# Vision tower on one core: the order of steps inside a pair of attention units

**Profiler page.** How to read it: one execution, slowest core, us unless ns; L and a number is a source line. 1 busy time by engine, 2 the same in 40 slices (tenths; PEclk the granted TensorE clock), 3 DMA queues, 4 the chain that set the end, 5 groups by cost and what they waited for, 6 DMA issues and landing times.

```text
span 2657.7 us, 35685 instructions
## 1 busy us (share of the span) xinstructions
PE 2016.8 (76%) x12440; PEld 1851.9 (70%) x12440; DVE 1135.4 (43%) x3201; ACT 801.1 (30%) x1907; POOL 727.2 (27%) x1831
## 2 busy tenths in 40 slices
PE   7984888868388767778777789966777967778991
PEld 7983777768267666668666788855666866778891
DVE  2531434443344434444445543434444444454436
ACT  1221332223122233233333234422332333324440
POOL 3561412220553421125212220044211611131003
PEclk8795555579555577678877699987767988769995
DMA  3094000035000000001000036630000100004651
GB/s 100 17 286 143 1 12 8 14 94 167 23 15 1 25 9 1 1 13 34 12 1 11 11 124 199 195 98 11 1 1 13 45 1 1 11 11 157 200 165 42
DMA packets 77414, 151.03 MB, mean 57 GB/s; under 512 B 6345, under 2 KB 56627, under 8 KB 77142
## 3 DMA queue, kind: packets, MB, share of 16 engines
q1 hardware_dynamic: 70902, 136.49, 16.3%
q0 software_dynamic: 6336, 12.26, 1.6%
HBM read 108.67 MB, written 41.05 MB: 56 GB/s over the span
## 4 chain that ended last, share of the span: by engine, by line
PE 45%; DVE 21%; issue 18%; ACT 5%; POOL 5%; DMA 3%; SPq 2%; DVEq 0%; POOLq 0%; ACTq 0%
PE ps_proj L1009 8%; PE ps_o L1064 7%; PE ps_proj L1084 6%; DVE prob L1426 5%; DVE negmax L1425 5%; PE ps_score L1042 4%; PE ps_score L1155 4%; PE ps_pt L983 3%; DVE prob L1423 3%; PE ps_proj L1138 3%; PE ps_proj L1022 2%; ACT prob L1246 2%; PE ps_proj L936 2%; DMA w_in<-w_all_dram 2%; SPq L812 2%
## 5 line engine op out<-in xcount | busy, mean ns | idle before, releaser
L1321 POOL TENSOR_SCALAR tmp<-rs,var 111x1 f32<-111x1 f32 x462 | 168.1, 364 | 1218.5 <-DVE rs L1397 1187.2
L983 PE MATMUL ps_pt<-const,prob 111*111 111x111 f32 x924 | 208.6, 352 | 161.8 <-ACT probt L1251 161.2
L1246 ACT ACTIVATE prob<-prob 111x333 f32<-111x333 f32 x308 | 148.0, 481 | 591.2 <-DVE prob L1426 591.2
L1155 PE MATMUL ps_score<-w,hid 128*112 128x192 f32 (+2 forms) x1680 | 309.0, 336 | 10.6 <-DVE x L1700 6.2
L983 PEld LDWEIGHTS ps_pt<-const,prob 111*111 111x111 f32 x924 | 176.6, 252 | 185.0 <-ACT prob L1246 176.2
L1155 PEld LDWEIGHTS ps_score<-w,hid 128*112 128x112 f32 (+2 forms) x1680 | 280.3, 182 | 13.2 <-DVE x L1700 7.5
L1064 PEld LDWEIGHTS ps_o<-v,probt 111*111 111x111 f32 x1584 | 250.2, 251 | 3.3 <-issue 2.6
L1064 PE MATMUL ps_o<-v,probt 111*111 111x65 f32 (+1 forms) x1584 | 247.7, 316 | 0.0
L1262 ACT ACTIVATE hid<-ps_proj 128x224 f32<-128x224 f32 (+2 forms) x360 | 134.1, 382 | 262.9 <-PE ps_proj L1138 262.8
L1309 POOL DMA_INDIRECT tin<-rows_out,idx x66 | 67.2, 1018 | 495.1 <-issue 385.0
L1084 PE MATMUL ps_proj<-wo,ot 128*111 128x192 f32 (+1 forms) x616 | 165.3, 427 | 25.9 <-ACT ot L1230 13.8
(11 more groups left out here) (214 smaller groups left out, 4444.9 us busy)
## 6 DMA issues: line engine op xcount, KB each, us to landing
w_in<-w_all_dram SPq DMA_DIRECT2D x66, 768.0 KB, 4.4
w<-w_all_dram SPq DMA_DIRECT2D x50, 576.0 KB, 5.0
rows_in<-w_lo SPq DMA_DIRECT2D x1, 12320.0 KB, 62.6
rows_out<-w_lo SPq DMA_DIRECT2D x1, 9240.0 KB, 85.7
tin<-rows_in SPq DMA_DIRECT2D x36, 224.0 KB
rows_out<-tout SPq DMA_DIRECT2D x36, 168.0 KB
patch<-patches_dram SPq DMA_DIRECT2D x11, 333.0 KB, 3.0
wo<-wo_all_dram SPq DMA_DIRECT2D x6, 576.0 KB, 3.9
```

The lines of the kernel that those rows point to most:

```text
L983: last = pe.transpose(ps_pt[0:TG, i * TG:(i + 1) * TG], prob[:, n % 4, i, :], ident)
L1155: last = pe.matmul(bank[0:n, 0:C], hid[:, i % 2, m, at:at + n], w2[:, slot, m, :], start=(m == 0), stop=(m == FC - 1))
L1246: act.activation(prob[:, at, :, :], prob[:, at, :, :], ACT.Exp).then_inc(prob_ready, 1)
L1321: link(pool.tensor_scalar(t, r, r, v, ALU.mult, ALU.mult))
```

**Old kernel.**

| what | before |
|---|---|
| median of 3 runs | 2679.45 us (2669.82 to 2680.93) |
| profiled execution, its own time | 2659.68 us |
| span in the profile | 2657.7 us |
| TensorE matmul busy | 2016.8 us (76%) |
| VectorE busy | 1135.4 us (43%) |
| ScalarE busy | 801.1 us (30%) |
| GpSimd busy | 727.2 us (27%) |
| mean granted TensorE clock | 0.752 |
| chain that ended last | PE 45%, DVE 21%, issue 18%, ACT 5%, POOL 5% |

**Task.**

```python
h = tok(x)                                     # patches @ W + b + pos, with a class token
h = layernorm(h + attn0(h))                    # stage NEIGH: scores less 0.2 x their 3x3 neighbours
h = layernorm(h + ffn0(h))                     # stage CAUSAL attention, then a top-2 mixture of experts
h = layernorm(h + attn1(h))                    # stage DIAG: no token attends to itself
h = layernorm(h + ffn1(h))                     # 4 T5 layers, each: attention with a bias, then an FFN
# every attention, 12 heads:
q, k, v = split_heads(norm(h) @ w_qkv)
y = softmax(q @ k.T * scale + mask_or_bias) @ v
h = h + y @ w_out
```

**Patch.** Within an iteration the exponentials of the new pair move behind both turns of the pair ahead: the first stands ahead of PV, the second at the end of the iteration. So step E now names one unit and not a pair. The fillers are no longer dealt out evenly: each group has six slots, three for each of its two iterations (behind the first PT, behind the second PT, behind PV), and att_fill names the slot of each step. Where up to two row turns A stood one after the other, at most one now stands in a half group. One A moves from the second group of a block to the first, and the QK projections of the next block, before half and half in the second and third group, are now a third and two thirds. The NEIGH stage and the FFN stages keep their order. Each engine executes the same instructions as before in another order.

```diff
--- before.py
+++ after.py
@@ -222,55 +222,62 @@
     return out
 
 
+COMB_AT = {0: ((3, 0), (4, 2)), 1: ((5, 1), (6, 5)), 2: ((7, 3),), 3: ((8, 1),), 4: ((9, 1),), 5: ((10, 1),)}
+
+
 def att_fill(a, g, last_stage, follower):
 
     s = ATTS[a]
     ffn_next = follower[0] == "ffn"
-    fill = []
-    if last_stage in COMBINED and g < G:
-        for c in (3 + 2 * g, 4 + 2 * g):
-            if c < G:
-                fill.append(("prev", ("COMB", c)))
-                if c + GAT_RING < G:
-                    fill.append(("prev", ("GAT", c + GAT_RING)))
+    slots = [[] for _ in range(6)]
+    if 2 <= g:
+        slots[0].append(("OT", g - 2, s.vparts - 1))
     if g < G:
         b = BLOCK_OF[g]
         i = g - BLOCKS[b][0]
         if b + 1 < NB:
             g0, n = BLOCKS[b + 1]
+            if i == 0:
+                slots[3].append(("A", g0))
             if i == 1:
-                fill += [("A", x) for x in range(g0 + 2, g0 + n)]
-                fill += [("QK", b + 1, j) for j in range(s.qk // 2)]
-            elif i == 2:
-                fill += [("QK", b + 1, j) for j in range(s.qk // 2, s.qk)]
+                for k, x in zip((0, 3), range(g0 + 1, g0 + n)):
+                    slots[k].append(("A", x))
+            if i:
+                sixth = s.qk // 6
+                for k, slot in enumerate((4, 5) if i == 1 else (1, 2, 4, 5)):
+                    first = (k if i == 1 else k + 2) * sixth
+                    slots[slot] += [("QK", b + 1, j) for j in range(first, first + sixth)]
+    if g + 1 < G:
+        for j in range(s.vparts):
+            slots[(1, 4)[j]].append(("V", g + 1, j))
     if 2 <= g:
-        fill.insert(0, ("OT", g - 2, s.vparts - 1))
-    if g + 1 < G:
-        fill += [("V", g + 1, j) for j in range(s.vparts)]
-    if 2 <= g:
-        fill.append(("Y", g - 2))
+        slots[2].append(("Y", g - 2))
+    if last_stage in COMBINED and g < G:
+        for c, k in COMB_AT.get(g, ()):
+            slots[k].append(("prev", ("COMB", c)))
+            if c + GAT_RING < G:
+                slots[k].append(("prev", ("GAT", c + GAT_RING)))
     if a == DIAG and g >= 3:
-        fill.append(("N2", g - 3))
+        slots[4].append(("N2", g - 3))
     if ffn_next and 3 <= g < G:
-        fill.append(("next", ("A", g - 3)))
+        slots[3].append(("next", ("A", g - 3)))
         if follower[1] in SPARSE and g >= 4:
-            fill.append(("next", ("L", g - 4)))
+            slots[2].append(("next", ("L", g - 4)))
             if g >= 5:
-                fill.append(("next", ("CNT", g - 5)))
-    if g < G and i == 0 and b + 1 < NB:
-        fill += [("A", x) for x in range(g0, min(g0 + 2, g0 + n))]
+                slots[5].append(("next", ("CNT", g - 5)))
     if not ffn_next and g == G - 1:
-        fill += [("next", ("A", x)) for x in range(3)]
+        for x in range(3):
+            slots[1 + x].append(("next", ("A", x)))
     if not ffn_next and g == G:
-        fill += [("next", x) for x in first_block(follower[1])]
+        slots[3] += [("next", x) for x in first_block(follower[1])]
     r = LOAD0[follower]
     if a == DIAG:
-        fill += {2: [("W1", r)], 9: [("W1", r + 1)], 10: [("W1", r + 2)]}.get(g, [])
+        slots[5] += {2: [("W1", r)], 9: [("W1", r + 1)], 10: [("W1", r + 2)]}.get(g, [])
     elif g == (2 if a == CAUSAL else 9):
-        fill.append(("W1", r))
+        slots[5].append(("W1", r))
     if s.t5 and 1 <= g:
-        fill.append(("OT", g - 1, 0))
-    return fill
+        slots[5].append(("OT", g - 1, 0))
+    return slots
 
 
 def att_order(a, last_stage, follower):
@@ -280,29 +287,23 @@
     for n in range(pairs + 2):
         g, p = divmod(n, 2)
         if p == 0:
-            fill = att_fill(a, g, last_stage, follower)
-            count, given, gap = len(fill), 0, 0
-        steps = []
+            slots = att_fill(a, g, last_stage, follower)
         if n < pairs:
-            steps += [("S", g, p), ("E", g, p)]
-        if 1 <= n <= pairs:
-            h, q = divmod(n - 1, 2)
-            steps += [("PT", h, 2 * q), ("PT", h, 2 * q + 1)]
+            out.append(("S", g, p))
+        for k in range(2):
+            if 1 <= n <= pairs:
+                h, q = divmod(n - 1, 2)
+                out.append(("PT", h, 2 * q + k))
+            out += slots[3 * p + k]
+        if n < pairs:
+            out.append(("E", g, 2 * p))
         if n >= 2:
-            steps.append(("PV", *divmod(n - 2, 2)))
-        for x in steps:
-            out.append(x)
-            if x[0] == "S":
-                continue
-            gap += 1
-            upto = min(-(-count * gap // 8), count)
-            out += fill[given:upto]
-            given = max(given, upto)
-        if p == 1:
-            out += fill[given:]
-            given = count
+            out.append(("PV", *divmod(n - 2, 2)))
+        out += slots[3 * p + 2]
+        if n < pairs:
+            out.append(("E", g, 2 * p + 1))
     last = ATTS[a].vparts - 1
-    out += fill[given:] + [("OT", G - 1, last), ("Y", G - 1)]
+    out += [("OT", G - 1, last), ("Y", G - 1)]
     if a == DIAG:
         out += [("N2", g) for g in range(G) if ("N2", g) not in out]
     return out
@@ -1234,16 +1235,14 @@
                 elif kind == "E":
                     _, g, u = step
                     a = st[1]
-                    for e in range(1 if a == NEIGH else 2):
-                        v = u if a == NEIGH else 2 * u + e
-                        n = SCORE[(st, "S", g, u) if a == NEIGH else (st, "S", g, u, e)]
-
-                        if ATTS[a].t5:
-                            act.wait_ge(shifted, unit(a - T5, g, v) + 1)
-                        else:
-                            act.wait_ge(score_taken[n % 2], n // 2 + 1)
-                        at = unit(a, g, v) % 4
-                        act.activation(prob[:, at, :, :], prob[:, at, :, :], ACT.Exp).then_inc(prob_ready, 1)
+                    n = SCORE[(st, "S", g, u) if a == NEIGH else (st, "S", g, u // 2, u % 2)]
+
+                    if ATTS[a].t5:
+                        act.wait_ge(shifted, unit(a - T5, g, u) + 1)
+                    else:
+                        act.wait_ge(score_taken[n % 2], n // 2 + 1)
+                    at = unit(a, g, u) % 4
+                    act.activation(prob[:, at, :, :], prob[:, at, :, :], ACT.Exp).then_inc(prob_ready, 1)
                 elif kind == "PT":
                     _, g, u = step
                     n = unit(st[1], g, u)
```

**After the run.** The changed kernel takes 2383.59 us, the median of 4 runs (2382.17 to 2395.08), beside 2674.64 us for the kernel before (4 runs). The profiled execution of the kernel before was 15 us under that median, so the two profiles differ by 277 us and not by 291.

A forecast was written before the change was run, and what follows sets the result against it. TensorE was taken to set the pace, stopping for ScalarE. Reachable stops of 4 x 32.7 = 131 us, 26 diagonal and about 10 causal made 167 us; some 60 per cent, 100 us, was counted on, predicting 2575 us, range 2490 to 2655.

The forecast's parts named there:

- Copies behind exponentials stop TensorE: Six later attention stages: ScalarE's copies queue behind exponentials awaiting shifted scores; TensorE stands 2.78 us before a second turn.
- No instruction is removed, so TensorE's own work stays: Whole kernel: the change only reorders instructions, so TensorE's own work was taken as unchanged.
- I count on some 60 per cent, 100 us: Six attention stages: 100 us of the reachable 167 us gained; part of the stops turn into other waits.
- 32.7 us per T5 stage: One T5 stage: stops of 9.2, 8.2 and 6.3 us behind ScalarE's copies and 9.0 us behind row turns.
- 167 us in all within reach: Six attention stages: 131 us from four T5 stages, 26 from the diagonal and about 10 from the causal stage.
- in the T5 stages instead of 131: Four T5 stages: reachable stops estimated at 4 x 32.7 = 131 us.
- in DIAG instead of 26: Diagonal attention stage: 26.0 us of stops behind the probability copy alone.
- the 10 us: Causal attention stage: about 10 us estimated as reachable.
- 9.2 + 8.2 + 6.3 = 23.7 us: One T5 stage: TensorE's stops behind ScalarE's copies, 9.2, 8.2 and 6.3 us.
- Single row turns save the 9.0 us of waits for them: One T5 stage: row turns stood in twos and threes, now singly; 9.0 us of stops behind them counted as reachable.
- The way to the other side, a second exponential that comes too late: Pair's end, behind fillers' copies: next second turn waits 1 us longer in 132 pairs, giving 2810 us; slower 0.06.

**Why the forecast had the right cause and missed the size.**

The forecast was 2575 us, in a range of 2490 to 2655; the kernel took 2383.59 us. The main cause of the gain is the one it named: ScalarE's copies stood behind exponentials that waited for scores. With the exponentials moved behind the copies and nothing else changed, the kernel took 2334.46 us beside 2677.05 us, a gain of 343 us, more than the 291 us of the whole change. The forecast counted on 100 us. In the six attention stages where the change acts 273.0 us went: 179.6 us of stops, in which TensorE ran no matmul, and 93.3 us of matmul time. The first was set too low, the second at nothing.

- *Copies behind exponentials stop TensorE: right.* Before, a copy of turned probabilities that TensorE had handed over by 1087.84 us began at 1090.90, behind an exponential that ended at 1090.67 and a copy of OT queued behind the same exponential, and TensorE stood for 2.78 us. After, a second turn of this kind waits 0.15 us. The Trainium skill's page "Perfetto Trace Analysis", section "Tensor Engine Instruction (MATMUL, LD_WEIGHTS)", calls ScalarE's queue strict FIFO; the trace agrees, since both copies left that queue only behind the exponential.
- *"No instruction is removed, so TensorE's own work stays": wrong, and this is the step that left out a term.* The count stayed at 12440 matmuls, but their busy time fell by 87.8 us on the page and by 93.3 us in the six stages, while the mean granted clock rose from 0.752 to 0.786. That this is the clock and not the order is shown by the exponentials moved alone: TensorE's order is that of before, the stops in the six stages fell by 358.9 - 197.5 = 161 us, and the busy time by another 155 us. Split by the clock that the two traces record, 707 us of the busy time ran at 0.50 and 335 us at 1.00 before, and 394 and 493 us with the exponentials moved; each part times its clock gives 689 and 690 us, the same work. There a removed stop brought nearly its own length again in shorter matmuls, in the whole change about half of it.
- *"I count on some 60 per cent, 100 us" of the stops: wrong, the term was mis-sized.* The forecast took 32.7 us per T5 stage from rows of the second one, called 167 us in all within reach, and took 40 per cent off for stops that would turn into other waits. The six stages held 358.9 us of stops, and the change took 179.6 us of them, a little more than all that was within reach: 149 us in the T5 stages instead of 131, 17.8 us in DIAG instead of 26, and 12.9 us in CAUSAL, for which the 10 us had no row behind them. The second T5 stage lost 34.0 us, the first and third 41 us each. Other waits did come up there, 11.2 us ahead of the scores, but waits that the forecast had not listed went as well. The three waits on ScalarE's copies that it summed there, 9.2 + 8.2 + 6.3 = 23.7 us, were 6.0 us after.
- *Single row turns save the 9.0 us of waits for them: wrong.* In the second T5 stage all waits for a turn's residual on VectorE come to 9.0 + 5.9 = 14.9 us before and to 15.8 us after. The change lets one turn of the stage's own into a half group, but two turns still meet where the turn of the next block and that of the next stage share a slot, and the second waits until VectorE has shifted two units of scores. With the turns put back in twos the kernel took 2427.82 us; its ratio to the kernel before, 0.8918 to 0.9118, overlaps that of the change, and most of the difference lay in one stage at a lower clock, so what single turns are worth stays open.
- *The way to the other side, a second exponential that comes too late: it did not happen.* TensorE's waits for an exponential itself are 1.7 us in the first T5 stage and 0.2 us in the second.
- *Not seen: the slots cost time.* With the fillers in the named slots and the exponentials still ahead of the copies the kernel took 2833.46 us beside 2677.05 us; with the exponentials behind the copies the slots cost 2383.59 - 2334.46 = 49 us. One part is a step of the following gate network placed straight ahead of a score, which must then wait for VectorE to empty its bank, 11.2 us in the second T5 stage. With these steps moved forward that wait was gone and the kernel took 2344.96 us.

The turn that waits, in the timeline of the kernel after (start us, length us, engine, line, operation, [idle before]):

```profile
1014.78 0.35 PE L888 MATMUL ps_turn<-const,xn 111*128 111x111 f32 x2
...
1018.12 0.50 DVE L1425 TENSOR_TENSOR prob<-prob,negmax 111x333 f32<-111x333 f32 x1
1018.66 0.33 DVE L1512 SCALAR_TENSOR_TENSOR xa_lo<-ps_turn,gainf,xa_hi 128x111 fp32r<-128x111 f32 x1
...
1019.52 0.60 PE L888 MATMUL ps_turn<-const,xn 111*128 111x111 f32 x2 [4.38 <-DVE xb L1515]
```

The first turn left the array by 1015.13. Its residuals on VectorE (L1512 and L1515) stand in the list behind the shifts of the pair just scored; the first starts at 1018.66, and TensorE waits 4.38 us: the same pattern as ScalarE's, one engine further, and the change left it in place.

**What to carry to other kernels.**

Where engines walk one shared list of steps, an instruction that waits for new data holds up every copy behind it on its engine; put the copies that others already wait for ahead of it, and do so before dealing out the fillers, since here that one move on ScalarE brought 343 us and the hand-made places cost 49 us. Where TensorE's granted clock lies between its levels, count a removed stop at more than its length: here 161 us of stops brought 155 us of shorter matmuls as well, and in the whole change 179.6 us brought 93.3. Do not count on it stage by stage: CAUSAL kept a clock of 0.52 though its stops fell from 35.9 to 23.0 us. Read each stage's stops from its length and busy time rather than multiply the largest waits of one stage, and look at each engine for the same pattern.

**What the runs showed of the hardware.**

Here a stop lengthened the matmuls behind it. Around the 4.38 us wait for a row turn just shown, which ended at 1019.52 us, the kernel after has these stretches (stretch and length; busy time of PE, PEld, DVE, ACT, POOL with counts; granted clock; DMA share; GB/s), and these matmuls of one shape (start us, length us):

```profile
1005.00:1014.70 9.70, 9.01 (x79) 8.14 (x78) 5.37 (x13) 4.09 (x10) 0.76 (x2) 1.00 0.00 0
...
1017.00:1020.00 3.00, 0.48 (x3) 0.52 (x4) 2.19 (x6) 0.00 (x0) 2.42 (x7) 0.50 0.00 0
1020.00:1023.50 3.50, 3.50 (x18) 3.42 (x17) 0.67 (x2) 1.87 (x5) 0.45 (x2) 0.50 0.02 5
1023.60:1036.00 12.40, 11.80 (x105) 10.75 (x104) 9.93 (x25) 6.47 (x18) 2.76 (x8) 1.00 0.00 1
```

```profile
1020.80 0.52 PE L1023 MATMUL ps_proj<-w_lo,xa_hi 128*111 128x384 f32 x1
...
1026.78 0.34 PE L1023 MATMUL ps_proj<-w_lo,xa_hi 128*111 128x384 f32 x1
```

The granted clock is 1.00, 2.4 GHz, while TensorE works ahead of the stop; it is 0.50, 1.2 GHz, in the later part of the stop and just behind it, though TensorE is then busy throughout, and 1.00 again after that. The same matmul of 384 columns takes 0.52 and 0.34 us. The page "TensorE: Matmul & The Clock Gate" of the Trainium skill says in its section "What's actually happening" that "the default state is throttled, and activity releases the throttle"; these rows agree, and the next ones show work that did not release it.

Less expected: a busy TensorE did not always have the full clock. With the gate steps moved forward, TensorE was busy 185.8 of CAUSAL's 200.7 us, at 0.50, and through all of the 17.2 us from 430.7 to 447.9; with the exponentials moved alone, 144.7 of 170.6 us, at 0.65. And NEIGH, which no run changes, took 250.0 us before and 239.3 us with the exponentials moved alone, with stops of 49.8 and 48.8 us (length less busy time), at clocks of 0.74 and 0.78. DIAG, with the same order on every engine, took 174.0 us at 0.63 in the changed kernel and 196.2 us at 0.51 with the gate steps moved forward (a run on another chip than the other experiments). So some 10 to 20 us of a stage can be the clock alone, and differences of that size between the experiments are given no cause here.
